# Local-attention layers: block-diagonal attention replaced by 32-row attention, with a new order on ScalarE, VectorE and GpSimd

**Trace summary.** The page is one execution under the profiler, slowest core; times in us unless marked ns, Lnnn a source line. Parts: engine busy times, 40 slices in busy tenths (PEclk is TensorE's granted clock), DMA queues, the critical chain, the costliest instruction groups (busy, mean ns, idle before and its releaser), DMA issues. The chain is left out here.

```text
span 3502.2 us, 111426 instructions
## 1 busy us (share of the span) xinstructions
PE 3037.6 (87%) x43488; PEld 2390.4 (68%) x43488; DVE 2560.8 (73%) x4192; ACT 2472.7 (71%) x4683; POOL 2373.9 (68%) x2486
## 2 busy tenths in 40 slices
PE   8999688888888888888888888888888888888885
PEld 6777576666666666667666667666667676666664
DVE  6666677777777777777778777778777777777774
ACT  4444577777777777777777777777777777777774
POOL 2222676776776777777777767777777777777672
PEclk9999899999999999999999999999999999999998
DMA  3000000000000000000000000000000000000000
GB/s 107 0 0 0 24 1 2 1 1 2 31 1 2 1 1 1 31 1 1 1 1 1 31 1 1 2 1 7 26 1 1 2 1 7 4 1 1 2 1 25
DMA packets 8836, 28.23 MB, mean 8 GB/s; under 512 B 1310, under 2 KB 3100, under 8 KB 7708
## 3 DMA queue, kind: packets, MB, share of 16 engines
q1 hardware_dynamic: 8172, 24.23, 2.0%
q10 hardware_dynamic: 432, 0.26, 0.0%
HBM read 22.39 MB, written 2.10 MB: 7 GB/s over the span
## 5 line engine op out<-in xcount | busy, mean ns | idle before, releaser
L1056 POOL TENSOR_TENSOR rcos<-rcos,rsin 128x512 f32<-128x512 f32 x768 | 968.0, 1283 | 417.1 <-DVE rsin L1120 417.1
L876 ACT ACTIVATE sq<-psum 128x512 f32<-128x512 f32 x768 | 463.3, 603 | 471.0 <-PE psum L714 454.9
L1079 POOL TENSOR_TENSOR rcos<-rcos,rn 128x1024 f32<-128x1024 f32 x384 | 727.1, 1915 | 15.0
L1120 DVE TENSOR_TENSOR rcos<-psum,tab 128x512 f32<-128x512 f32 x768 | 525.2, 684 | 210.7 <-ACT sq L876 199.7
L727 PE MATMUL psum<-ident_sb,rcos 128*128 128x128 f32 x3072 | 476.8, 278 | 166.1 <-ACT qT L904 95.2
L727 PEld LDWEIGHTS psum<-ident_sb,rcos 128*128 128x128 f32 x3072 | 369.6, 141 | 329.2 <-POOL rcos L1079 121.1
L712 PE MATMUL psum<-wqkv_hi,xs_hi 128*128 128x512 f32 x1152 | 541.6, 470 | 38.2 <-issue 28.6
L1120 DVE TENSOR_TENSOR rsin<-psum,tab 128x512 f32<-128x512 f32 x768 | 521.5, 679 | 0.0
L765 PE MATMUL psum<-bd,v_sb 128*64 128x128 f32 x6144 | 394.0, 282 | 143.0 <-ACT bd L886 142.2
L886 ACT COPY bd<-pT 32x512 f32<-32x512 f32 x768 | 470.8, 613 | 13.0 <-DVE pT L1109 5.7
L714 PE MATMUL psum<-wqkv_hi,xs_lo 128*128 128x512 f32 x1152 | 465.6, 404 | 0.0
(11 more groups left out here) (120 smaller groups left out, 5415.0 us busy)
## 6 DMA issues: line engine op xcount, KB each, us to landing
wqkv_sb<-wqkv_dram SPq DMA_DIRECT2D x6, 1536.0 KB, 7.3
wout_sb<-wout_dram SPq DMA_DIRECT2D x6, 512.0 KB, 3.9
out_dram<-xin SPq DMA_DIRECT2D x8, 256.0 KB, 2.0
w_sb<-w_dram SPq DMA_DIRECT2D x6, 341.0 KB, 7.6
xin<-xT_in_dram SPq DMA_DIRECT2D x1, 1792.0 KB, 9.5
w_raw<-wi_dram SPq DMA_DIRECT2D x5, 256.0 KB, 2.7
w_raw<-wo_dram SPq DMA_DIRECT2D x5, 256.0 KB, 2.9
w_sb<-w_dram SPq DMA_DIRECT2D x6, 128.0 KB
```

Of the source, the lines that this page charges most:

```text
L876: nc.scalar.activation(sq[:, c, :], psum[:, b, :], ACT.Square).then_inc(sq_done, 1)
L1056: last = nc.gpsimd.tensor_tensor(c[:, :, own], c[:, :, own], s[:, :, other], ALU.add)
L1079: nc.gpsimd.tensor_tensor(t, t, rn[:, j % 2, HEADS * qk:HEADS * (qk + 1)].unsqueeze(2).to_broadcast([P, HEADS, HD]), ALU.mult).then_inc(re ...
L1120: last = nc.vector.tensor_tensor(dst.rearrange("p (h e) -> p h e", e=HD), src, tab[:, t:t + 1, :].to_broadcast([P, 8, HD]), ALU.mult)
```

**Starting point.**

| what | before |
|---|---|
| median of 3 runs | 3508.35 us (3506.55 to 3508.96) |
| profiled execution: its own time, its span | 3504.34 us, 3502.2 us |
| PE busy | 3037.6 us (87%) |
| PEld busy | 2390.4 us (68%) |
| DVE busy | 2560.8 us (73%) |
| ACT busy | 2472.7 us (71%) |
| POOL busy | 2373.9 us (68%) |
| granted TensorE clock, mean | 0.979 |

**Computes.**

```python
for i in range(6):
    x = attn_layer(shift_tokens(x), Wqkv[i], q_scale[i], k_scale[i], Wo[i]) + x
    x = ffn_layer(shift_tokens(x), ln_g[i], ln_b[i], W1[i], b1[i], W2[i], b2[i]) + x

def attn_layer(x, Wqkv, qs, ksc, Wo):        # 16 heads of 64
    q, k, v = split(x @ Wqkv, 3)
    q, k = l2norm(q) * qs, l2norm(k) * ksc
    q = q * cos * scale + rotate_half(q) * sin * scale
    k = k * cos / scale + rotate_half(k) * sin / scale
    # the window is 32, as long as a sample: causal attention inside each sample
    attn = softmax(where(mask, -big, q @ k.T * 8.0))
    return (attn @ v) @ Wo

def ffn_layer(x, g, bln, W1, b1, W2, b2):
    xn = (x - mean) / sqrt(var + 1e-5) * g + bln
    a, gate = split(xn @ W1 + b1, 2)
    return a * gelu(gate) @ W2 + b2
```

**Patch.**

- Attention of one tile goes from 16 matmuls of 128 rows and 128 columns over `bd` to 64 matmuls of 32 rows and 32 columns straight from `pT`, and its output goes into the two banks of the scores and no longer into the ring x. `bd` and its four copies a tile on ScalarE are gone. The copy of the output to `oT` is one instruction over both banks. The scores wait until that copy is done.
- TensorE: attention comes in two halves, behind the value projections 4 and 5 and ahead of the scores. Projections 0 to 3 still alternate with the transposes.
- ScalarE: `normalized` goes ahead of the squares of j = 3; all four squares alternate with the transposes' copies; `take_oT` follows the values, `deviation` comes ahead of `guess_norms`, and the exponentials come last.
- VectorE: `transpose_p` is behind the rotary steps of q in every tile, both sums of squares come behind all rotary steps, and the residual add of attention is ahead of the sum of the exponentials in every tile.
- GpSimd: `divide_deviation` goes ahead of `refine_norms`, and the product of the probabilities with the reciprocal sums goes between the q and the k product with the norms.

```diff
@@ PE
 def score(it, j):
     m = it * GT + j - 1
     pe.wait_ge(s_done, known(m))
+    pe.wait_ge(oT_done, known(m))
...
-def attend(it, j):
+def attend(it, j, f):
     m = it * GT + j - 2
-    pe.wait_ge(bd_done, known(m + 1))
-    for f in range(2):
-        b = x_ring.bank(("av", j, f))
-        pe.wait_ge(x_free[b], x_ring.nth(("av", j, f), it) - 1)
-        pe.wait_ge(const_loaded, 80)
-        for i in range(4):
-            for odd in range(2):
-                hh = 2 * (4 * f + i) + odd
-                last = nc.tensor.matmul(
-                    psum[64 * odd:64 * odd + 64, X0 + b, i * P:(i + 1) * P],
-                    v_sb[:, (j - 2) % 4, hh * HD:(hh + 1) * HD], bd[:, HP * odd + 4 * f + i, :],
-                    start=True, stop=True)
-        last.then_inc(x_full[b], 1)
+    if f == 0:
+        pe.wait_ge(pT_done, known(m + 1))
+        pe.wait_ge(s_done, known(m + 1))
+        pe.wait_ge(const_loaded, 80)
+    else:
+        pe.wait_ge(av_full, known(m * 4 + 2))
+    for hp in range(HP):
+        for o in range(2):
+            t = slice(SEQ * (2 * f + o), SEQ * (2 * f + o + 1))
+            for odd in range(2):
+                hh = 2 * hp + odd
+                at = f * HP * SEQ + SEQ * hp
+                last = nc.tensor.matmul(
+                    psum[64 * odd:64 * odd + 64, S0 + o, at:at + SEQ],
+                    v_sb[t, (j - 2) % 4, hh * HD:(hh + 1) * HD], pT[t, HP * odd + hp, :],
+                    start=True, stop=True)
+            if hp == HP - 1:
+                last.then_inc(av_full, 1)
...
 def turn(it):
     for j in range(GT):
-        for c in range(6):
-            project(it, j, c)
-            if c < 4:
-                transpose_qk(it, j, c)
-        if j == 2: mean_x(it)
-        if j == 3: ffn_up(it, j)
-        score(it, j)
-        attend(it, j)
-        if j == 3: ffn_down(it, j)
-        if j == 2: mean_square(it)
-        project_out(it, j)
+        for c in range(4):
+            project(it, j, c)
+            transpose_qk(it, j, c)
+        project(it, j, 4)
+        if j == 2: mean_x(it)
+        attend(it, j, 0)
+        project(it, j, 5)
+        attend(it, j, 1)
+        if j == 3: ffn_up(it, j)
+        score(it, j)
+        if j == 2: mean_square(it)
+        project_out(it, j)
+        if j == 3: ffn_down(it, j)
@@ ACT
-def block_diagonal(it, j):
-    m = it * GT + j - 2
-    act.wait_ge(pT_done, known(m + 1))
-    for b in range(TB):
-        t = slice(SEQ * b, SEQ * b + SEQ)
-        last = nc.scalar.copy(bd[t, :, t], pT[t, :, :])
-    last.then_inc(bd_done, 1)
...
-def take_oT(it, j, halves):
-    for f in halves:
-        b = x_ring.bank(("av", j, f))
-        act.wait_ge(x_full[b], x_ring.nth(("av", j, f), it))
-        nc.scalar.copy(oT[:, 4 * f:4 * f + 4, :], psum[:, X0 + b, :].rearrange(
-            "p (i t) -> p i t", t=TILE)).then_inc(x_free[b], 1)
+def take_oT(it, j):
+    m = it * GT + j - 2
+    act.wait_ge(av_full, known(m * 4 + 4))
+    nc.scalar.copy(oT[:, :, :].rearrange("p h (f o t) -> p o f h t", o=2, t=SEQ),
+                   psum[:, S0:S0 + 2, :].rearrange("p o (f h t) -> p o f h t", f=2, t=SEQ)
+                   ).then_inc(oT_done, 1)
...
 turn(it), the new order:
+        if j == 3: normalized(it)
+        for c in range(4):
+            square(it, j, c)
+            if c == 0: next_shift(it, j)
+            if c == 1 and j == 2: take_parameters(it)
+            take_qkT(it, j, c)
+        values(it, j, 4)
+        if j == 2: square_centred(it)
+        values(it, j, 5)
+        take_oT(it, j)
+        if j == 3: gelus(it, j)
+        if j == 2: deviation(it)
+        guess_norms(it, j)
+        exponentials(it, j)
@@ POOL
 turn(it), the new order:
+        if j == 3: normalized_low(it)
+        shift_lo((j + 1) % 2, n + 1)
+        swapped_add(it, j, 0)
+        swapped_add(it, j, 1)
+        if j == 2: divide_deviation(it)
+        refine_norms(it, j)
+        multiply_norms(j, 0).then_inc(q_ready, 1)
+        pool.wait_ge(rinv_done, known(n))
+        nc.gpsimd.tensor_tensor(p_sb, p_sb, rinv, ALU.mult).then_inc(pn_done, 1)
+        multiply_norms(j, 1).then_inc(k_ready, 1)
@@ DVE
 turn(it), the new order:
+        rotary(it, j, 0)
+        rotary(it, j, 1)
+        transpose_p(it, j)
+        if j == 2: centre(it)
+        rotary(it, j, 2)
+        rotary(it, j, 3)
+        sum_squares(j, 0)
+        sum_squares(j, 1)
+        guard_sums(it, j)
+        if j == 3: gate(it, j)
+        subtract_max(it, j)
+        add_attention(it, j)
+        sum_exp(it, j)
+        if j == 3: add_ffn(it, j)
```

More of the change, by code:

```diff
@@ L90, in has_use @@
         return has_cd(it, j)
-    if kind in ("av", "wo"):
+    if kind == "wo":
         return has_ef(it, j)
@@ L158, in x_ring_keys @@
         if j == 2:
[L159 to L162, removed]
+            keys += [("mean", j, 0), ("var", j, 0)]
         keys += [("wo", j, 0)]
@@ L624, in build @@
         pT = sbuf(ctx, "pT", [P, HEADS, SEQ])
-        bd = sbuf(ctx, "bd", [P, HEADS, TILE])
         oT = sbuf(ctx, "oT", [P, HP, TILE])
@@ L654, in group_of @@
             return x[:, bass.ds(((it - 1) & (GROUPS - 1)) * GB, GB), :]
-        zeroed, pads_zeroed = sem("zeroed"), sem("pads_zeroed")
+        zeroed = sem("zeroed")
         w1_hi_done, w1_lo_done = sem("w1_hi_done"), sem("w1_lo_done")
@@ L671, in build @@
         pT_done = sem("pT_done")
-        bd_done = sem("bd_done")
+        av_full, oT_done = sem("av_full"), sem("oT_done")
         res_done = sem("res_done")
@@ L776, in project_out @@
                     pe.wait_ge(x_free[b], x_ring.nth(("wo", j, 0), it) - 1)
+                    pe.wait_ge(oT_done, known(it * GT + j - 1))
                     for hp in range(HP):
-                        if hp % 4 == 0:
-                            key = ("av", j, hp // 4)
-                            pe.wait_ge(x_free[x_ring.bank(key)], x_ring.nth(key, it))
                         last = nc.tensor.matmul(psum[:, X0 + b, 0:TILE], wout_sb[:, hp, :], oT[:, hp, :],
@@ L831, in turn @@
                 def turn(it):
+                    front = has_front(it)
                     for j in range(GT):
-                        for c in range(6):
-                            if has_front(it):
+                        cd, ef = has_cd(it, j), has_ef(it, j)
+                        mid, last = j == 2 and has_ffn(it), j == 3 and has_ffn(it)
+                        for c in range(4):
+                            if front:
                                 project(it, j, c)
-                            if c < 4 and has_cd(it, j):
+                            if cd:
                                 transpose_qk(it, j, c)
-                        if j == 2 and has_ffn(it):
+                        if front:
+                            project(it, j, 4)
+                        if mid:
                             mean_x(it)
-                        if j == 3 and has_ffn(it):
+                        if ef:
+                            attend(it, j, 0)
+                        if front:
+                            project(it, j, 5)
+                        if ef:
+                            attend(it, j, 1)
+                        if last:
                             ffn_up(it, j)
-                        if has_cd(it, j):
+                        if cd:
                             score(it, j)
-                        if has_ef(it, j):
-                            attend(it, j)
-                        if j == 3 and has_ffn(it):
+                        if mid:
+                            mean_square(it)
+                        if ef:
+                            project_out(it, j)
+                        if last:
                             ffn_down(it, j)
-                        if j == 2 and has_ffn(it):
-                            mean_square(it)
-                        if has_ef(it, j):
-                            project_out(it, j)
                 pe.wait_ge(zeroed, 1)
@@ L876, in square, with values @@
                     nc.scalar.activation(sq[:, c, :], psum[:, b, :], ACT.Square).then_inc(sq_done, 1)
-                def block_diagonal(it, j):
-                    m = it * GT + j - 2
-                    act.wait_ge(pT_done, known(m + 1))
-                    if isinstance(it, int) and m == 0:
-                        act.wait_ge(pads_zeroed, 1)
-                    for b in range(TB):
-                        t = slice(SEQ * b, SEQ * b + SEQ)
-                        last = nc.scalar.copy(bd[t, :, t], pT[t, :, :])
-                    last.then_inc(bd_done, 1)
[L889 to L894, removed]
+                def values(it, j, c):
+                    b = a_ring.bank(("qkv", j, c))
+                    act.wait_ge(a_full[b], a_ring.nth(("qkv", j, c), it))
+                    nc.scalar.copy(v_sb[:, j, (c - 4) * 512:(c - 3) * 512], psum[:, b, :]).then_inc(a_free[b], 1)
                 def take_qkT(it, j, f):
@@ L936, in guess_norms, with deviation @@
```

(161 more changed lines are left out.)

**Effect.** New time over old: 1.159, so slower.

The changed kernel takes 4068.05 us (median of 4 runs, 4065.19 to 4075.58) against 3508.65 us for the kernel before on the same chip: ratio 1.159 (95% interval 1.156 to 1.162), 559 us more, or 11.7 us for each of the 48 turns. The profiled execution has a span of 4063.4 us and a mean granted clock of 0.889.

What follows compares the result with a forecast made beforehand. TensorE was taken to lead, with waits, in 48 turns of four tiles. The four cycles sum to 66.9 against 63.7 us, 3.2 us more, times 48 is 154 us: 3660 us, range 3540 to 3770.

Steps and rivals of the forecast that it cites:

- 7.0 us after the scores' end: Next tile's key transpose, waiting for the softmax through GpSimd's order, was to start 7.0 us after the scores.
- 3.75, 1.05 and half of 3.77 us: After the scores: maximum through sum and reciprocal reach 3.75 us; then 1.05 us and half of 3.77 us before the transpose.
- The scores' wait for the copy: Attention writes the scores' banks, so scores wait for the copy out: 1.1 us by two value copies, 1.35 with hand-over.
- 0.85 us a half: TensorE's attention as 128 small records in two halves, estimated at 0.85 us each; the 32 wide ones took 1.97 us.
- the forecast's terms make 2.39: On TensorE ahead of the copy and scores: attention half, projection, attention half, given as 2.4 us together.
- Tile by tile: Cycles of a turn: two come to 14.6 and, with the mean, 15.4 us; up projection 21.5; over the down projection 15.4.
- 1.6 were taken: The scores on TensorE, behind the copy of the attention output, were put at 1.6 us in the tile's cycle.

**Why the direction was right and the size wrong.**

**The main cause.** The forecast was 3660 us, 154 us more than before, and the kernel took 4068.05 us, 559 us more. On GpSimd, which works in order, the change puts the product of the probabilities with the reciprocal sums ahead of the key product with the norms. So the next tile's key transposes (the third of its four) wait for the whole softmax, and the scores behind them as well: a loop from scores to scores that the kernel did not have. With the key product put back in front, and nothing else, the kernel took 3756.76 us and not 4068.05: 311 of the 559 us. And the kernel before with only this order took 3790.03 us against 3504.51, 286 us more. The effect is there with the old attention and with the new.

**The forecast of that loop was right as a mechanism.** It said that the third transposes would start 7.0 us after the scores' end (the terms it names, 3.75, 1.05 and half of 3.77 us, make 6.7). The trace shows 8.6 us, from the end at 1487.99 us to the transposes at 1496.59 us, 1.62 us of it as TensorE's wait. The 1.6 us of difference are in the main one term, the output projection: it was taken at about its 2 us of before and took 3.78. In the run where extra matmuls kept the clock up through that stretch it took 2.02 us, and the transposes started 6.9 us after the scores.

**The step that failed: all of the sum was at full clock.** The forecast priced each new wait as itself and the matmuls at full-clock durations. The granted clock was 0.88 over the layers (0.99 before): of its two levels, 1.2 and 2.4 GHz, the lower one holds for some 18 us of a turn. TensorE's busy time grew by 8.0 us a turn and its idle time by 3.5; the attention's own matmuls account for 1.2 us of the 8.0 (two halves of 1.13 us a tile against 1.97 us). The clock fell behind the wait for the attention output's copy ahead of the scores, which the forecast had as 1.35 us: in 2200 us, in or within 2 us behind 79 of its 87 occurrences the clock fell, in 3 more it was already down. The slow scores and output projection then stood on the chain that the next transposes wait for. By the Trainium skill, "TensorE: Matmul & The Clock Gate", section "HAM oscillation — how this bites in real kernels", waits between bursts of matmuls bring the clock to half, so that each next burst starts slow. Its example has DMA waits of about 3 to 5 us. The trace shows the same with a shorter wait: the output projection took 3.78 us behind a gap of 1.45 us, and 2.02 us with the gap filled.

**Filling the gap shows the cause of the slow clock, not its whole price.** With eight extra matmuls in it the kernel took 3998.26 us, 70 us less, and the clock no longer fell there. The two attention halves alone don't bring it down: in j = 3 the up projection follows them without a gap, and the clock stays at 1.0. With the gap filled it fell behind the waits for GpSimd. Fewer waits also raise the clock: its mean rose from 0.889 to 0.917 with the key product in front, and that one edit took 3.5 us of idle and 2.8 us of busy time out of a turn.

**The scores' wait for the copy** was forecast with the right length (1.35 us; 1.45 us in the trace). With the attention moved to other banks, so that the scores don't wait for the copy, the kernel took 3912.6 us, 155 us less, and 87 us less where the key product was in front too.

**The small matmuls were estimated too cheap.** The forecast had 0.85 us a half. A half takes 1.06 us from its start to the projection behind it, and 3.02 us pass for two halves with a projection between, where the forecast's terms make 2.39: 0.63 us a tile, 2.5 us a turn. Against the kernel before it is 0.36 us a tile (2.33 against 1.97 us). By the Trainium skill, "TensorEngine Tiling (Array Packing)", section "Key Properties", a change of tiling mode drains TensorE. The trace fits that: in the run with the attention in other banks, the key product in front and the feed-forward steps back, the last matmul of a projection starts 0.44 and 0.33 us ahead of the two halves, and 0.23 us ahead of another matmul of the projection. That the drain is what takes this time was not tested.

**Tile by tile**, from the start of one tile's scores to the next, forecast against trace: j = 0 15.4 and 16.6 us, j = 1 14.6 and 17.5, j = 2 15.4 and 18.3, j = 3 21.5 and 22.7. The sum is 66.9 against 75.1 us. The two in the middle missed most, 2.9 us each. Of that of j = 1, 1.6 us are the chain with the slow output projection, 0.5 us the mask and the scores at half the clock (2.07 us where 1.6 were taken), and 0.7 us the attention. So the clock was the larger step missed and the price of the small matmuls the smaller.

**What stays open.** With the key product in front, the attention in other banks and the feed-forward steps where they had been, the kernel took 3638.91 us, and 134 us above the kernel before are left. The reading is the sum of the attention's 0.36 us a tile (70 us in 192 tiles), the 1.06 us wait for the mean's bank that the moved banks brought (50 us in 48 turns), the gaps named "issue" inside the scores and the output projection, in which the trace shows nothing waited for (1.4 us a turn, 66 us), and a clock of 0.926, less the waits that the change removed. None of these was run alone, nor was the new order on VectorE, so how the 134 us divide is not shown.

**What to carry to other kernels.**

On an engine that works in order, an instruction that waits long must not stand ahead of one that is ready and that the busiest engine needs: here one swap cost 286 us. Where a change adds a wait to TensorE, price it twice, as itself and as the work behind it at half the clock, above all if that work is on the chain that ends the next wait. Relief for an engine off the critical path (419 us on ScalarE here) is worth only the waits that it ends, here the 2.8 us a turn for the block-diagonal copy.

**What the runs showed of the hardware beyond that.**

- The clock's fall did not go by the length of the gap alone. From 1100 to 3300 us of the changed kernel, read in steps of 0.5 us, it fell 107 times. It fell in or within 2 us behind 79 of the 87 waits ahead of the scores, of 1.2 to 1.5 us, each behind two attention halves of 32-row matmuls (in 3 more it was already down), and never between or within the halves of j = 3, which have no gap behind them. Of the waits for GpSimd, which stand behind projections, it fell behind 23 of the 45 of 1.85 to 2.1 us, behind none of the 13 of 1.55 to 1.85 us, and behind 2 of the 29 that were longer. It stayed at 1.0 through waits of 1.88 and 2.93 us in these two stretches (clock third from the right):

```profile
1512.00:1514.00 2.00, 0.29 (x2) 0.00 (x0) 2.00 (x4) 0.92 (x2) 2.00 (x3) 1.00 0.00 0
1528.00:1532.00 4.00, 1.07 (x7) 0.65 (x6) 2.77 (x6) 2.12 (x4) 3.69 (x7) 1.00 0.00 0
```

- With the attention in other banks and the key product in front, a gap of 1.06 us stands ahead of the first attention half of j = 2. The clock fell within 3 us behind it in 17 of 32 turns, and in 23 of 33 turns with the feed-forward steps back as well. What decides between a fall and none was not found.

- The 36,000 more instructions moved 9.42 MB of instructions instead of 3.67 MB. In the runs with the attention in the transposes' banks, gaps of 0.2 to 1.2 us named "issue" stood inside the scores and the output projection, 42.9 to 45.8 us in 2200. The changed kernel moves the same 9.42 MB, and its list of waits has none inside the scores or the output projection. That instruction loading causes them was not tested.
